# Counting edges in one pass of seven single tiles per block

### Which function is being tuned?

```python
dst = jax.random.randint(jax.random.fold_in(_gk, 3), (10000,), 0, 625, jnp.int32)
_o = jnp.argsort(dst, stable=True)
dst = dst[_o]
...
# attention layer
e = jax.nn.leaky_relu(as_n[src] + ad_n[dst], NEG_SLOPE)
e_max = jax.lax.stop_gradient(jax.ops.segment_max(e, dst, num_segments=N))
ex = jnp.exp(e - e_max[dst])
denom = jax.ops.segment_sum(ex, dst, num_segments=N)
alpha = ex / (denom[dst] + 1e-16)
msg = alpha[:, :, None] * h[src]
out = jax.ops.segment_sum(msg, dst, num_segments=N)
...
# relational layer
msg = xw[edge_type, src]
count = jax.ops.segment_sum(onehot, dst, num_segments=num_nodes)
inv = jnp.where(count > 0, 1.0 / jnp.maximum(count, 1.0), 0.0)
msg = msg * inv[dst, edge_type][:, None]
agg = jax.ops.segment_sum(msg, dst, num_segments=num_nodes)
```

### What does the change do?

Tiles are counted singly and not in pairs (`EG = 1`), a pass has seven tiles and seven one-hot slots (`SLOTS = 7`), and the ranges of each block are found over 80 tiles. The transposes for the bounds take six PSUM banks instead of four. VectorE loads the bounds of five blocks at once. Three buffers take the counts that come back, in place of five. The dot products of the first chunk come one block earlier.

```diff
-EG = 2
+EG = 1
 NG = ET // EG
-SLOTS = 2 * EG
+SLOTS = 7
+MOST = -(-ET // SLOTS)
+ETP = SLOTS * MOST
+LOADED = 5
+BACK = 3
...
-NB = 16
+NB = 18
...
-            if w == 6:
+            if w == 5:
                 yield ("rows_lo", chunk(0, 0))
-            if 6 < w < 12:
-                yield ("dots", chunk(0, 0), 2 * w - 14, 2 * w - 12)
+            if 5 < w < 11:
+                yield ("dots", chunk(0, 0), 2 * w - 12, 2 * w - 10)
...
-        cr_back = sc("cr_back", [P, NT, R * N], U16, NT * R * N * 2)
+        cr_back = sc("cr_back", [P, BACK, R * N], U16, BACK * R * N * 2)
...
-                    q = acquire(*s, banks=4)
+                    q = acquire(*s, banks=6)
...
+                        if d >= BACK:
+                            sp.wait_ge(*at("edge counts", d - BACK))
...
-                    V.tensor_copy(edgef[:, :, :], edge32[:, :, :]).then_inc(*up("count_step", "edges float"))
+                    V.memset(edgef[:, 0:2, ET:], -1.0)
+                    V.tensor_copy(edgef[:, :, :ET], edge32[:, :, :]).then_inc(*up("count_step", "edges float"))
...
-                        b0 = (place[fill_of[s]] + 2 * side) * BANK
-                        last = V.tensor_reduce(reach[:, side, :].rearrange("p (h w) -> p h w", h=2),
-                                               ps[:1, b0:b0 + 2 * BANK].rearrange("p (h n) -> p h n", h=2)[
-                                                   :, :, :8 * NG].rearrange("p h (w g) -> p h w g", w=8),
+                        b0 = (place[fill_of[s]] + 3 * side) * BANK
+                        last = V.tensor_reduce(reach[:, side, :].rearrange("p (h w) -> p h w", h=3),
+                                               ps[:1, b0:b0 + 3 * BANK].rearrange("p (h n) -> p h n", h=3)[
+                                                   :, :, :6 * NG].rearrange("p h (w g) -> p h w g", w=6),
                                                AX.X, ALU.max)
...
-                    upto = dve.value_load(bounds[0:1, 0, w + 1:w + 2], min_val=0, max_val=NW * NG // 2)
-                    shift = dve.value_load(bounds[0:1, 1, w:w + 1], min_val=-NW * ET, max_val=ET - SLOTS)
+                    if w % LOADED == 0:
+                        _, ends = nc.values_load_multi_w_load_instructions(
+                            bounds[0:1, 0, w + 1:w + 1 + LOADED], engines=[mybir.EngineType.DVE], min_val=1,
+                            max_val=NW * MOST)
+                        _, shifts = nc.values_load_multi_w_load_instructions(
+                            bounds[0:1, 1, w:w + LOADED], engines=[mybir.EngineType.DVE], min_val=-NW * ETP,
+                            max_val=ETP - SLOTS, skip_runtime_bounds_check_because="it only makes an address, and that is bounded below")
+                    upto, shift = ends[w % LOADED], shifts[w % LOADED]
```

More of the change, by code:

```diff
@@ L558, in build @@
         span = sc("span", [1, 4, NB + 1], F32, 16 * NB + 16)
-        halve = sb("halve", [1, NB, NG // 2], F32, o1)
+        halve = sb("halve", [1, NB, MOST], F32, o1)
         bounds = sc("bounds", [1, 2, 20], I32, 160)
@@ L567, in build @@
         tiny = sc("tiny", [P, 1], F32, 4)
-        edgef = sc("edgef", [P, 3, ET], F32, 3 * ET * 4)
+        edgef = sc("edgef", [P, 3, ETP], F32, 3 * ETP * 4)
         deg = sc("deg", [P, NW], F32, 4 * NW)
@@ L916, in _ @@
                         for w in range(NB):
-                            c0 = (place[q] + 2 * side + w // 8) * BANK + NG * (w % 8)
+                            c0 = (place[q] + 3 * side + w // 6) * BANK + NG * (w % 6)
                             last = nc.tensor.transpose(ps[:1, c0:c0 + NG], touch[:, 1 + side, w:w + 1],
@@ L923, in _ @@
                     _, passes = nc.values_load_multi_w_load_instructions(
-                        bounds[0:1, 0, :NW + 1], engines=[mybir.EngineType.PE], min_val=0, max_val=NW * NG // 2)
+                        bounds[0:1, 0, :NW + 1], engines=[mybir.EngineType.PE], min_val=0, max_val=NW * MOST)
                 elif kind == "degree_T":
@@ L1070, in _ @@
                         sp.wait_ge(*at("counts out", w - 1))
-                        sp.dma_start(cr_back[:, d, :].rearrange("p (r n) -> p r n", r=R),
+                        if d >= BACK:
+                            sp.wait_ge(*at("edge counts", d - BACK))
+                        sp.dma_start(cr_back[:, d % BACK, :].rearrange("p (r n) -> p r n", r=R),
                                      cr_scr[R * P * d:R * P * d + R * P, :].rearrange("(p r) n -> p r n", r=R)).then_inc(
@@ L1551, in sum_relations @@
                 T = V.tensor_tensor
-                T(cn[:, b, :N], cr_back[:, d, :N], cr_back[:, d, N:2 * N], ALU.add).then_inc(
+                T(cn[:, b, :N], cr_back[:, d % BACK, :N], cr_back[:, d % BACK, N:2 * N], ALU.add).then_inc(
                     *up("edge_sums", "two relations", d))
                 dve.wait_ge(*at("two relations", d))
-                T(cn[:, b, :N], cn[:, b, :N], cr_back[:, d, 2 * N:3 * N], ALU.add).then_inc(
+                T(cn[:, b, :N], cn[:, b, :N], cr_back[:, d % BACK, 2 * N:3 * N], ALU.add).then_inc(
                     *up("edge_sums", "edge counts", d))
@@ L1682, in _ @@
                         *up("count_step", "touched"))
-                    V.tensor_copy(edgef[:, :, :], edge32[:, :, :]).then_inc(*up("count_step", "edges float"))
+                    V.memset(edgef[:, 0:2, ET:], -1.0)
+                    V.tensor_copy(edgef[:, :, :ET], edge32[:, :, :]).then_inc(*up("count_step", "edges float"))
                     dve.wait_ge(*at("edges float"))
-                    V.scalar_tensor_tensor(out=edgef[:, 1, :], in0=edgef[:, 1, :], scalar=float(R),
-                                           in1=edgef[:, 2, :], op0=ALU.mult, op1=ALU.add).then_inc(
+                    V.scalar_tensor_tensor(out=edgef[:, 1, :ET], in0=edgef[:, 1, :ET], scalar=float(R),
+                                           in1=edgef[:, 2, :ET], op0=ALU.mult, op1=ALU.add).then_inc(
                         *up("count_step", "edge keys"))
@@ L1704, in _ @@
                     step(V.tensor_tensor(halve[:, :, :], span[:, 1, :NB].rearrange("p (w o) -> p w o", o=1).to_broadcast(
-                        [1, NB, NG // 2]), iota16[:1, 1:NG + 1].rearrange("p (o j t) -> p o j t", o=1, t=2)[
-                            :, :, :, 0].to_broadcast([1, NB, NG // 2]), ALU.is_ge))
+                        [1, NB, MOST]), iota16[:1, 1:ETP + 1].rearrange("p (o j t) -> p o j t", o=1, t=SLOTS)[
+                            :, :, :, 0].to_broadcast([1, NB, MOST]), ALU.is_ge))
                     step(V.tensor_reduce(span[:, 1, :NB], halve[:, :, :], AX.X, ALU.add))
-                    step(V.tensor_scalar(span[:, 3, :NB], span[:, 1, :NB], -2.0, float(NG), ALU.mult, ALU.add))
+                    step(V.tensor_scalar(span[:, 3, :NB], span[:, 1, :NB], float(-SLOTS), float(ETP), ALU.mult, ALU.add))
                     step(V.tensor_tensor(span[:, 0, :NB], span[:, 0, :NB], span[:, 3, :NB], ALU.min))
@@ L1712, in _ @@
                                              ALU.add))
-                    V.tensor_copy(bounds[:, 0, :NB], span[:, 2, :NB])
+                    V.tensor_copy(bounds[:, 0, :NW + 1], span[:, 2, :NW + 1])
                     step(V.tensor_scalar(span[:, 0, :NW], span[:, 0, :NW], float(EG), None, ALU.mult))
@@ L1725, in _ @@
                         continue
-                    upto = dve.value_load(bounds[0:1, 0, w + 1:w + 2], min_val=0, max_val=NW * NG // 2)
-                    shift = dve.value_load(bounds[0:1, 1, w:w + 1], min_val=-NW * ET, max_val=ET - SLOTS)
+                    if w % LOADED == 0:
[6 more added lines that the diff above has]
+                    upto, shift = ends[w % LOADED], shifts[w % LOADED]
                     with dve.Fori(came, upto) as g:
-                        tile = nc.s_assert_within(g * SLOTS + shift, 0, ET - SLOTS,
+                        tile = nc.s_assert_within(g * SLOTS + shift, 0, ETP - SLOTS,
                                                   skip_runtime_bounds_check_because=
```

### What does the profiler show before the change?

How to read it: one execution, slowest core, us unless ns; L and a number is a source line. 1 busy time by engine, 2 the same in 40 slices (tenths; PEclk the granted TensorE clock), 3 DMA queues, 4 the chain that set the end, 5 groups by cost and what they waited for, 6 DMA issues and landing times.

```text
span 1829.0 us, 27203 instructions
## 1 busy us (share of the span) xinstructions
PE 1549.6 (85%) x10165; PEld 1494.1 (82%) x10165; DVE 865.7 (47%) x2157; ACT 583.9 (32%) x1170; POOL 537.8 (29%) x681
## 2 busy tenths in 40 slices
PE   3977889997878899976899999999999998456787
PEld 3656889897878898976899999999999997456687
DVE  5776776324366763244634223141321224589733
ACT  2323443322334433221332222222221122256521
POOL 3224332332333323322322332323132231322222
PEclk9977999998989999977899999999999999768897
DMA  2221111122211101212111122212123222100012
GB/s 86 75 65 48 47 37 34 35 81 66 85 52 47 42 29 42 79 64 99 56 39 41 53 63 60 58 56 58 33 74 86 71 76 82 44 18 1 2 46 92
DMA packets 88073, 101.63 MB, mean 56 GB/s; under 512 B 9502, under 2 KB 80693, under 8 KB 87946
## 3 DMA queue, kind: packets, MB, share of 16 engines
q1 hardware_dynamic: 71290, 68.86, 13.1%
q10 hardware_dynamic: 16656, 31.07, 5.1%
HBM read 88.12 MB, written 11.78 MB: 55 GB/s over the span
## 4 chain that ended last, share of the span: by engine, by line
PE 60%; DVE 13%; issue 9%; DMA 7%; ACT 6%; POOL 4%; DVEq 1%; ACTq 0%; POOLq 0%; SPq 0%
PE ps L815 36%; PE ps L992 6%; PE ps L878 6%; PE ps L974 4%; DVE prob L1871 3%; DMA xl<-x_scratch 2%; DMA stage<-in_W 2%; PE ps L845 2%; DVE junk L1823 2%; PE ps L1013 1%; POOL pairs L1103 1%; PE ps L950 1%; PE ps L1036 1%; DVE prob L1879 1%; ACT pairs L1192 1%
## 5 line engine op out<-in xcount | busy, mean ns | idle before, releaser
L1103 POOL TENSOR_TENSOR pairs<-stage,pairs 128x256 fp32r<-128x256 f32 (+3 forms) x472 | 371.3, 805 | 862.5 <-ACT pairs L1192 861.6
L815 PE MATMUL ps<-pairs,XB 128*125 128x256 f32 (+2 forms) x2880 | 423.6, 309 | 41.4 <-DVE asp L1823 24.3
L815 PEld LDWEIGHTS ps<-pairs,XB 128*125 128x125 f32 (+1 forms) x2880 | 414.0, 197 | 44.8 <-issue 38.5
L815 PE MATMUL ps<-pairs,XA 128*125 128x256 f32 (+3 forms) x2655 | 379.2, 305 | 11.5 <-DVE asp L1823 6.0
L815 PEld LDWEIGHTS ps<-pairs,XA 128*125 128x125 f32 (+2 forms) x2655 | 374.0, 191 | 13.4 <-DVE asp L1823 6.4
L1192 ACT ACTIVATE pairs<-stage 128x256 fp32r<-128x256 f32 (+3 forms) x472 | 188.9, 423 | 551.6 <-PE ps L815 417.4
L878 PE MATMUL ps<-AT,Hg 125*128 125x314 f32 (+1 forms) x1080 | 165.7, 314 | 7.1 <-ACT full L1250 4.0
L1520 DVE TENSOR_TENSOR Hl<-ps,Hl 125x768 fp32r<-125x768 f32 (+3 forms) x57 | 43.6, 818 | 265.7 <-ACT Hl L1242 265.7
L878 PEld LDWEIGHTS ps<-AT,Hg 125*128 125x128 f32 (+1 forms) x1080 | 160.7, 190 | 8.5 <-ACT full L1250 4.6
L845 PE MATMUL ps<-ident,prob 125*125 125x125 f32 x475 | 87.5, 337 | 78.1 <-ACT full L1250 32.0
L845 PEld LDWEIGHTS ps<-ident,prob 125*125 125x125 f32 x475 | 77.1, 242 | 85.4 <-ACT full L1250 33.2
(11 more groups left out here) (212 smaller groups left out, 1690.1 us busy)
## 6 DMA issues: line engine op xcount, KB each, us to landing
stage<-in_W SPq DMA_DIRECT2D x192, 128.0 KB, 2.3
stage<-in_rel SPq DMA_DIRECT2D x99, 192.0 KB, 2.4
stage<-in_root SPq DMA_DIRECT2D x91, 64.0 KB, 1.8
x_scratch<-xo ACTq DMA_DIRECT2D x15, 375.0 KB
xl<-x_scratch ACTq DMA_DIRECT2D x15, 375.0 KB
stage<-in_rel SPq DMA_DIRECT2D x42, 128.0 KB, 2.1
stage<-in_root SPq DMA_DIRECT2D x12, 192.0 KB, 2.4
stage<-in_W SPq DMA_DIRECT2D x12, 192.0 KB, 2.5
```

The lines of the kernel that those rows point to most:

```text
L815: last = mm(o, X[:rows, xi, a, P * (s0 + t):P * (s0 + t) + m], pair(n, b), start=k == 0 and i == 0 and t * pitch % BANK == 0, stop=k == le ...
L1103: nc.gpsimd.tensor_tensor(pair(n, 1), staged(n), pair(n, 0).bitcast(F32), ALU.subtract).then_inc(*up("weights_lo", "weights lo", n))
```

### What were the times without the change?

| what | value |
|---|---|
| time, median of 3 runs (lowest to highest) | 1830.79 us (1828.66 to 1831.6) |
| the profiled execution: its own time | 1830.77 us |
| the profiled execution: its span | 1829.0 us |
| granted TensorE clock, mean of the span | 0.918 |
| busy in the span: TensorE / VectorE / ScalarE / GpSimd | 85% / 47% / 32% / 29% |
| busy from 40 to 150 us: VectorE, of each 10 us | 6.88, 7.02, 6.82, 7.78, 9.58, 6.62, 7.55, 7.81, 8.93, 8.01, 4.25 |
| busy from 40 to 150 us: TensorE, of each 10 us | 8.80, 9.92, 9.84, 8.82, 8.87, 8.26, 9.02, 8.54, 4.34, 8.12, 7.72 |

### What happened to the run time?

The kernel now needs 1.4% less time.

The changed kernel takes 1804.17 us (median; 1802.43 to 1807.09), the one before 1829.72 us in the runs beside it. The ratio is 0.9863, with a 95% interval from 0.9844 to 0.9883: it is faster by 25.6 us, some 21 to 29 us by the interval. The forecast was 1817 us, 1806 to 1826: the direction is right and the size is not.

The account below looks back on a forecast made before the run. The prediction took VectorE and TensorE to wait for each other in turn in the count stage, which is on the path. Its terms, 7 + 12 - 3 - 2 = 14 us gained, gave 1817 us, range 1806 to 1826.

Parts of the forecast that it names:

- All blocks take one pass of seven: Count stage: one pass of seven tiles per block, 105 tiles in place of 120, sparing VectorE 7 us.
- The feared second pass: Count stage: ranges over seven tiles; nine blocks' second passes cost 30 us, ending near 1846 us; slower given 0.06.
- 12 of VectorE's 28.1 us of idle time are regained: VectorE before the count stage's one-hots: seven slots and three loads of bounds, not fifteen, regain 12 us idle.
- TensorE sets a floor of about 4.7 us a block: Count stage: 14 matmuls plus 2.9 us of other work limit early blocks' gain to about 1 us each.
- About 3 us are lost at the start: Before the first one-hot: longer reductions over 80 tiles, six banks held, ten registers loaded; about 3 us lost.
- the three terms: Count stage: 7 us of spared VectorE work, 12 us of regained idle time, minus 3 us at the start.
- About 2 us more are lost in later waits: Later waits, not located further: about 2 us subtracted from the gain, with no reason given.

### Why was the prediction right in direction and short in size?

The kernel became 25.6 us faster (1829.72 to 1804.17 us; ratio 0.9863, 0.9844 to 0.9883). The main cause is the count stage, where each block's tiles now go in one pass and not two: with the PSUM banks put back to their old places and all else of the change kept, the kernel took 1811.27 us against 1826.54 us before, 15.3 us less. The second cause lies outside that stage: the step that finds each block's range of tiles takes six PSUM banks instead of four, which turns the ring in which all later groups of matmuls get their banks. That one number changed in the kernel before gave 1819.75 us, 6.8 us less. The two add up to 22.1 us. Of the 3.5 us left, 3.2 us lie between the two sets of runs of the kernel before (1829.72 us beside the changed kernel, 1826.54 us in the 21 later runs): against the later set the change is worth 22.4 us, and the two causes cover it.

- *All blocks take one pass of seven, 105 tiles; 15 x 0.47 = 7 us of VectorE's work go.* Right: the trace has 105 tiles instead of 120. The feared second pass came in no block.
- *12 of VectorE's 28.1 us of idle time are regained.* Right: 16.6 us are left, 11.5 us regained, though 6.8 of the 28.1 us were the one wait ahead of the first block, which could not be regained. The reason given, that VectorE fills the next block while TensorE multiplies and that it loads bounds less often, was right for the one pass with more slots: with one pass of eight tiles per block, 120 tiles as before and loads in each block, the kernel took 1816.99 us, 9.5 us less, and the early blocks fell from 5.68 to 4.83 us. It was wrong for the bounds loaded three times rather than fifteen: with a load in each block and all else of the change kept, it took 1804.81 us, no different within the spread of the runs.
- *TensorE sets a floor of about 4.7 us a block.* Close: early blocks take 4.56 us.
- *About 3 us are lost at the start.* Too much: 1.8 us, by the start of the first weight tile. Together the three terms come to 7 + 12 - 3 = 16 us, and 15.3 us were measured with the banks put back.
- *About 2 us more are lost in later waits.* This is the step that failed, in size and in sign. It stood, without a reason, for all that comes behind the count stage, and the forecast took six banks instead of four for a cost at the start only. In truth the six banks moved the second projection's chunks in the two wide layers to banks that nobody was reading. Two waits of TensorE for VectorE's dot products, 2.99 us each, vanished together with the slower matmuls behind them (1.76 and 1.71 us), and the kernel gained some 7 us: 6.8 us with the six banks alone, and 7.1 us were lost when they alone were taken back. With 7 in place of -2 the forecast's sum is 7 + 12 - 3 + 7 = 23 us, and the time 1808 us.

The trace of before had the sign of it. The page's row of the matmuls on `XA`, the second projection's among them, showed 11.5 us of idle time, 6.0 of them behind the dot products (`asp`); after, 5.5 us are left. And `acquire` shows that a group's banks depend on how many were handed out before it. The row before, and after:

```profile
L815 PE MATMUL ps<-pairs,XA 128*125 128x256 f32 (+3 forms) x2655 | 379.2, 305 | 11.5 <-DVE asp L1823 6.0
...
L819 PE MATMUL ps<-pairs,XA 128*125 128x256 f32 (+3 forms) x2655 | 375.6, 303 | 5.5 <-DVE XA L1526 4.3
```

### What carries over to other kernels?

Where buffers are handed out in a ring by a running counter, a request of another size early on moves every later one. List who gets which bank before and after such a change, and look for two groups that are alive at once and share one; this is worth a try by itself, with one number changed. Where two engines hand slots to each other in a loop, see how often a block makes one wait for the other. Here two passes of four tiles became one pass with a slot for each tile, with the tiles still 120: that alone gave 9.5 us, and the fewer tiles with all other edits of the stage some 6 us more.

### What was not expected of the hardware?

- The load of two registers left VectorE idle for 0.81 us in the kernel before, and the load of ten for 3.64 us at 63 to 67 us in the kernel after: loading together did not make a register much cheaper (0.41 and 0.36 us).
- The last blocks of the stage ran at the lower of TensorE's two clock levels, 1.2 and not 2.4 GHz: the same 14 matmuls took 2.11 us at 59 us, where the granted clock was 1.00 (50 to 70 us), and 3.92 us at 123 us, where it was 0.50 (120 to 130 us). Before that, at 108 to 112 us, TensorE had stood still for 3.52 us waiting for one-hots. A stage that becomes shorter can end at the lower level all the same. The windows after (the granted clock is the third number from the end) and TensorE's wait:

```profile
50.00:60.00 10.00, 10.00 (x71) 8.62 (x70) 6.70 (x28) 2.77 (x7) 1.89 (x3) 1.00 0.20 61
60.00:70.00 10.00, 9.93 (x70) 8.19 (x68) 6.34 (x25) 3.82 (x8) 1.74 (x3) 1.00 0.35 102
...
120.00:130.00 10.00, 8.47 (x34) 6.58 (x33) 8.20 (x36) 3.01 (x7) 2.88 (x2) 0.50 0.23 71
```

```profile
111.77 2.74 PE L954 MATMUL ps<-srcs,dsts 125*125 125x313 f16 x8 [3.52 <-DVE dsts L1751]
```
